# Four graph layers on one core: in the last layer, x of the next graph transposed by VectorE and SBUF-to-SBUF transfers

**Profile.** How to read it: one execution, slowest core, us unless ns; L and a number is a source line. 1 busy time by engine, 2 the same in 40 slices (tenths; PEclk the granted TensorE clock), 3 DMA queues, 4 the chain that set the end, 5 groups by cost and what they waited for, 6 DMA issues and landing times. The chain is left out here.

```text
span 1455.9 us, 27370 instructions
## 1 busy us (share of the span) xinstructions
PE 1404.2 (96%) x9876; PEld 1104.5 (76%) x9876; DVE 1029.7 (71%) x2044; ACT 877.6 (60%) x1568; POOL 310.7 (21%) x524
## 2 busy tenths in 40 slices
PE   6999999999999999999979878999999999999997
PEld 4899999988888888888868646666666666666665
DVE  5988888863332342252278687898989999999896
ACT  3666666662132141141143566898989898989896
POOL 2234333430010010020082014022221212121112
PEclk9999999999999999999999998999999999999999
DMA  7000000010000000000000005434251515152510
GB/s 235 1 1 1 0 0 0 0 40 0 1 1 0 0 0 0 0 0 0 0 1 1 0 0 116 120 67 135 55 150 41 153 38 152 38 152 59 140 32 16
DMA packets 39679, 63.59 MB, mean 44 GB/s; under 512 B 4896, under 2 KB 22688, under 8 KB 39584
## 3 DMA queue, kind: packets, MB, share of 16 engines
q1 hardware_dynamic: 39072, 61.29, 16.1%
q0 software_dynamic: 512, 1.05, 0.4%
HBM read 39.26 MB, written 18.87 MB: 40 GB/s over the span
## 5 line engine op out<-in xcount | busy, mean ns | idle before, releaser
L1772 DVE CUSTOM_DVE_ANT_0 l_e_s<-l_pS,keep_neg_a 128x1024 f32<-128x1024 f32 x256 | 311.4, 1217 | 19.0 <-PE l_pS L1619 18.8
L1707 ACT ACTIVATE l_e_s<-l_e_s,l_rmin 128x1024 f32<-128x1024 f32 x256 | 296.3, 1158 | 11.8 <-DVE l_rmin L1772 9.7
L1602 PEld LDWEIGHTS l_pE<-keep_ident,l_e_s 128*128 128x128 f32 x2048 | 222.1, 141 | 92.5 <-issue 80.4
L1602 PE MATMUL l_pE<-keep_ident,l_e_s 128*128 128x128 f32 x2048 | 280.7, 279 | 2.6 <-ACT l_et L1715 1.5
L1619 PE MATMUL l_pS<-l_k,l_q 128*128 128x512 f32 x512 | 191.9, 456 | 5.2 <-DMA l_q<-l_lo_s 5.2
L1715 ACT COPY l_et<-l_pE 128x512 f32<-128x512 f32 x256 | 148.8, 581 | 31.0 <-PE l_pE L1602 29.2
L1781 DVE COPY l_et<-l_pE 128x512 f32<-128x512 f32 x192 | 131.9, 687 | 17.1 <-PE l_pE L1602 17.0
L525 ACT ACTIVATE l_e_s<-l_e_s,l_rmin 128x1024 f32<-128x1024 f32 x64 | 73.8, 1153 | 113.2 <-DVE l_rmin L647 113.2
L1633 PE MATMUL l_pV<-l_et,l_v_n 128*32 128x256 f32 x2048 | 136.4, 385 | 0.0
L461 PEld LDWEIGHTS l_pV<-l_h_n,l_et 128*128 128x128 f32 x992 | 119.3, 191 | 7.3 <-DVE first_y L661 1.9
L461 PE MATMUL l_pV<-l_h_n,l_et 128*128 128x128 f32 x992 | 121.6, 276 | 0.3 <-DVE first_y L661 0.2
(11 more groups left out here) (259 smaller groups left out, 2775.6 us busy)
## 6 DMA issues: line engine op xcount, KB each, us to landing
l_k<-k_stage SPq DMA_DIRECT2D x28, 512.0 KB, 8.5
l_q<-q_stage SPq DMA_DIRECT2D x56, 256.0 KB, 5.2
keep_x_all<-in_x SPq DMA_DIRECT2D x8, 512.0 KB, 7.1
l_a_f<-in_adj SPq DMA_DIRECT2D x8, 512.0 KB, 10.5
out_x<-l_y SPq DMA_DIRECT2D x32, 128.0 KB, 1.9
k_stage<-l_hi_s SPq DMA_DIRECT2D x7, 512.0 KB, 2.7
k_stage<-l_lo_s SPq DMA_DIRECT2D x7, 512.0 KB, 3.6
q_stage<-l_hi_s SPq DMA_DIRECT2D x7, 512.0 KB, 2.7
```

The lines of the kernel that those rows point to most:

```text
L1602: last = nc.tensor.transpose(pE[k][:, j * P:(j + 1) * P], e_s[:, st % 4, (4 * k + j) * P:(4 * k + j + 1) * P], keep.ident[:])
L1707: nc.scalar.activation(e_s[:, st % 4, :], e_s[:, st % 4, :], ACT.Exp, bias=rmin[:, st:st + 1], scale=-1.0, accum_out=rsum[:, st // 8, st % ...
L1772: nc.vector.tensor_tensor_reduce(out=e_s[:, st % 4, :], in0=pS[st % 2][:].rearrange("p a b -> p (a b)"), in1=keep.neg_a[:, 2 * ib + i2, :] ...
```

**Timings so far.**

| | before |
|---|---|
| median time, us (lowest to highest of 3) | 1457.15 (1456.96 to 1460.64) |
| the profiled execution's own time, us | 1457.73 |
| span of the profile, us | 1455.9 |
| PE busy, us (share) | 1404.2 (96%) |
| PEld busy | 1104.5 (76%) |
| DVE busy | 1029.7 (71%) |
| ACT busy | 877.6 (60%) |
| POOL busy | 310.7 (21%) |
| DMA | 39679 packets, 63.59 MB |

**Computes.**

```python
def _layernorm(x, axis=-1, eps=1e-05):
    m = jnp.mean(x, axis=axis, keepdims=True)
    v = jnp.var(x, axis=axis, keepdims=True)
    return (x - m) / jnp.sqrt(v + eps)
...
def _L3_gnn_ref(h, W, adj):                  # h 8x1024x128, W 128x384, adj 1024x1024
    B, N, IN_DIM, OUT_DIM, H = (2, 2048, 128, 128, 4)
    HEAD_DIM = OUT_DIM // H
    Bn, Nn, _ = h.shape
    qkv = h @ W
    qkv = qkv.reshape(Bn, Nn, 3, H, HEAD_DIM).transpose(2, 0, 3, 1, 4)
    q, k, v = (qkv[0], qkv[1], qkv[2])
    mask = jnp.where(adj == 0, -jnp.inf, 0.0)
    scores = jnp.einsum('bhid,bhjd->bhij', q, k) / np.sqrt(HEAD_DIM) + mask
    attn = jax.nn.softmax(scores, axis=-1)
    out = jnp.einsum('bhij,bhjd->bhid', attn, v)
    return out.transpose(0, 2, 1, 3).reshape(Bn, Nn, OUT_DIM)
x = _layernorm(x + _L0_gnn_ref(x, adj, ...), axis=-1)
x = _layernorm(x + _L1_gnn_ref(x, adj, adj, ...), axis=-1)
x = _layernorm(x + _L2_gnn_ref(x, adj, ...), axis=-1)
x = _layernorm(x + _L3_gnn_ref(x, L3_gnn_W, adj), axis=-1)
return x
```

**Change tried.** For every graph but the first, x is no longer copied by GpSimd and transposed by TensorE. At steps 3 and 4 VectorE transposes the 32x32 blocks of x of the next graph (`turn_blocks`), four tiles of nodes at a time, into `lo_s`, which must be free by then. SyncE then issues 16 transfers from SBUF to SBUF (`place_blocks`), one for each pair of a block row and a block column, which put the blocks where they belong in `xT`, in pieces of 128 bytes. TensorE waits for them before the K product of step 12. Graph 0 is made as before.

```diff
--- before.py
+++ after.py
@@ -1384,9 +1384,11 @@
     PW = 2 * P
     SCALE = float(HD) ** -0.5
     X, K, V, Q = range(4)
-    PREP = {10: (X, 0), 11: (X, 1), 12: (K, 0), 13: (K, 1), 20: (Q, 0), 21: (Q, 1), 22: (V, 0), 23: (V, 1)}
+    PREP = {3: (X, 0), 4: (X, 1), 12: (K, 0), 13: (K, 1), 20: (Q, 0), 21: (Q, 1), 22: (V, 0), 23: (V, 1)}
     ORDER = list(PREP.values())
     NP = len(ORDER)
+    MADE = sum(kind != X for kind, n in ORDER)
+    PLACED = 16 * (P // 32) ** 2
     BOTH = range(1, STEPS, 4)
     ATTEND = {0: [0, 1], 2: [2, 3], 4: [4, 5], 6: [6, 7]}
     LOADS = 16 * 4
@@ -1422,14 +1424,14 @@
 
         START = [p_prep[:], pE[0][:], pE[1][:], pV[:]] * 2
         s = {n: m.sem(n) for n in (
-            "x_cur", "x_ps", "x_left", "hi_done", "k_out", "q_out", "kq_in", "q_in1", "first_k0", "first_k1", "first_k2", "first_k3",
+            "xT_in", "x_ps", "x_left", "hi_done", "k_out", "q_out", "kq_in", "q_in1", "first_k0", "first_k1", "first_k2", "first_k3",
             "first_q0", "first_q1", "first_q2", "first_q3",
             "s_ps", "l_done", "e_done", "et_ps0", "et_ps1", "et_done0", "et_done1", "v_ps", "oT_done", "o_ps",
             "rinv_done", "turned_left", "y_done", "out_done0", "out_done1",
             "z_act", "first_dve", "z_ps", "y2_done")}
         s["passed"] = passed
 
-        CREDIT = {"l_done": 2, "et_ps1": 4, "et_done0": 1, "et_done1": 1, "v_ps": 2, "x_cur": 1, "oT_done": 1, "o_ps": 2, "x_left": 1,
+        CREDIT = {"l_done": 2, "et_ps1": 4, "et_done0": 1, "et_done1": 1, "v_ps": 2, "oT_done": 1, "o_ps": 2, "x_left": 1,
                   "out_done0": 16, "out_done1": 16}
         block = ctx.enter_context(nc.Block())
 
@@ -1460,6 +1462,16 @@
             def stage(dst, sem, parts):
                 for k, src in enumerate(parts):
                     sp.dma_start(dst[k], as_f32(src)).then_inc(s[sem], 16)
+
+            def place_blocks(b):
+
+                done(sp, "x_left", b * NP + ORDER.index((X, 1)) + 1)
+                sp.sem_inc(s["passed"], 1)
+                turned = as_f32(lo_s[:]).rearrange("p (q t c) -> p q t c", q=4, c=32)
+                placed = xT[:].rearrange("p (t q c) -> p t q c", q=4, c=32)
+                for g in range(4):
+                    for q in range(4):
+                        sp.dma_start(placed[32 * q:32 * q + 32, :, g, :], turned[32 * g:32 * g + 32, q, :, :]).then_inc(s["xT_in"], 16)
 
             def stage_k(b):
 
@@ -1501,6 +1513,8 @@
             def step(at, st):
                 if (behind := at(st - 15)) and behind[2] % 8 == 7:
                     store(behind[0], behind[2] // 8)
+                if PREP.get(st) == (X, 1) and (later := at(st + STEPS)):
+                    place_blocks(later[0])
                 if st == 14 and (later := at(st + STEPS)):
                     stage_k(later[0])
                     stack_k(later[0], later[1])
@@ -1542,16 +1556,7 @@
                 stack_first(pool, q_parts, q4, h, slice(0, BANK), f"first_q{h}")
             norm2.normalise_by_pool(nc, pool, x[:, 1], 0, range(NT))
 
-            def take_x(b, par):
-
-                pool.wait_ge(norm2.normed, b * NT)
-                if not isinstance(b, int) or b > 1:
-                    pool.wait_ge(s["v_ps"], (b - 1) * PAIRS + CREDIT["v_ps"])
-                nc.gpsimd.tensor_copy(v_n[par][:].rearrange("p t c -> p (t c)"), keep.x_all[:, bass.ds(b * BC, BC)]).then_inc(s["x_cur"], 1)
-
             def step(at, st):
-                if st == 8 and (later := at(STEPS)):
-                    take_x(later[0], later[1])
                 if (behind := at(st - 14)) and behind[2] % 8 == 7:
                     n, v = behind[0] * PAIRS + behind[2] // 8, behind[2] // 8
                     norm.pool(nc, pool, y[:, v % 2], y[:, v % 2], n, v % 2)
@@ -1568,7 +1573,7 @@
             def prepare(b, par, kind, n):
                 j = ORDER.index((kind, n))
                 start = isinstance(b, int) and b == 0
-                pX, x_t = (START[j], keep.x_all[:, 0:BC].rearrange("p (t c) -> p t c", c=C)) if start else (p_prep, v_n[par])
+                pX = START[j] if start else p_prep
                 if start and kind == X and n == 0:
                     pe.wait_ge(norm1.normed, NT // 2)
                 elif start and kind == X:
@@ -1576,15 +1581,15 @@
                 elif start:
                     done(pe, "x_left", max(n + 1, j - 3))
                 else:
-                    if j == 0:
-                        pe.wait_ge(s["x_cur"], b + 1)
+                    if (kind, n) == (K, 0):
+                        pe.wait_ge(s["xT_in"], PLACED * b)
                     free(pe, "x_left", b * NP + j)
                 turned = (b - 1) * PAIRS + list(PREP)[j] // 8 - 1
                 if not isinstance(turned, int) or turned > 0:
                     pe.wait_ge(s["turned_left"], turned)
                 if kind == X:
                     for t in range(4):
-                        last = nc.tensor.transpose(pX[:, t * P:(t + 1) * P], x_t[:, 4 * n + t, :], keep.ident[:])
+                        last = nc.tensor.transpose(pX[:, t * P:(t + 1) * P], x[:, 0, 4 * n + t, :], keep.ident[:])
                 elif kind == V:
                     for t in range(4):
                         at = (4 * n + t) * P
@@ -1648,7 +1653,7 @@
             def step(at, st):
                 if now := at(st):
                     turn(*now)
-                if st in PREP and (later := at(st + STEPS)):
+                if st in PREP and PREP[st][0] != X and (later := at(st + STEPS)):
                     prepare(later[0], later[1], *PREP[st])
                 if ahead := at(st + 3):
                     scores(*ahead)
@@ -1693,7 +1698,7 @@
                     act.wait_ge(s["k_out"], 32 * b)
                 if (kind, n) == (V, 0) and start:
                     done(act, "x_left", ORDER.index((V, 0)))
-                act.wait_ge(s["x_ps"], b * NP + ORDER.index((kind, n)) + 1)
+                act.wait_ge(s["x_ps"], b * MADE + ORDER.index((kind, n)) + 1)
                 hi = first_k[0] if start and kind == K else hi_s
                 if kind == X:
                     nc.scalar.copy(xT[:, part], pX[:]).then_inc(s["x_left"], 1)
@@ -1754,7 +1759,24 @@
 
         @block.vector
         def _(dve):
+            def turn_blocks(b, half):
+
+                if half == 0:
+                    if b == 1:
+                        first_stacked(dve, range(NH))
+                        dve.wait_ge(s["q_in1"], LOADS * NH)
+                    else:
+                        dve.wait_ge(s["q_out"], 32 * (b - 1))
+                    done(dve, "x_left", b * NP)
+                    dve.wait_ge(norm2.normed, b * NT)
+                    dve.sem_inc(s["passed"], 1)
+                tiles = slice(half * NT // HALVES, (half + 1) * NT // HALVES)
+                turned = as_f32(lo_s[:]).rearrange("p (q t c) -> p t q c", q=4, c=32)
+                nc.vector.transpose(turned[:, tiles], x[:, b, tiles, :].rearrange("p t c -> p (t c)")).then_inc(s["x_left"], 1)
+
             def prepare(b, par, kind, n):
+                if kind == X and not (isinstance(b, int) and b == 0):
+                    turn_blocks(b, n)
                 if kind in (K, Q):
                     part = slice(n * BANK, (n + 1) * BANK)
                     start = isinstance(b, int) and b == 0
```

**Outcome.** Run time went up by 0.53%.

| | before | after |
|---|---|---|
| median time, us | 1457.95 (6 executions) | 1464.88 (6 executions) |
| ratio, 95% interval | | 1.0053, 1.0036 to 1.0070 |
| span of the profile, us | 1455.9 | 1462.7 |
| PE busy, us | 1404.2 | 1402.4 |
| DVE busy, us | 1029.7 | 1036.0 |

A forecast was written before the change was run, and what follows sets the result against it. It took TensorE to set the pace in the last layer, 79.82 of 80.00 us busy. Sum: 1457.15 - 6 (TensorE's transposes) + 7.3 (wait for `lo_s`) + 1 (VectorE's block transposes) = 1459.5 us, range 1452 to 1473.

The forecast's parts named there:

- the band of 0.3%: Whole kernel: time within 0.3% of the kernel before, chance 0.46; faster by more 0.14, slower by more 0.40.
- One-time wait for `lo_s`: Graph 1's first block transpose waits for every first stacking of q; VectorE stands until about 907.4, 7.3 us on the path.
- TensorE's gain: Eight transposes a graph leave TensorE: 0.85 us a graph, about 6 us over seven graphs.
- VectorE's transposes: Two block transposes a graph beside the finishing of a pair, about 0.65 us each; slack on average, 1 us allowed in all.
- Placement just in time: Each graph, VectorE's step 4 to K product: 14.5 us available; data 7.7 us, issues 10 us, plus landing.

**Why the prediction was right about the direction and low on the loss.**

The forecast was 1459.5 us, about 2 us slower than before. Measured were 1464.88 us, about 7 us slower, within the stated range of 1452 to 1473 and outside the band of 0.3% that the forecast called likeliest. The main cause is a wait that occurs once. The new first step, a block transpose by VectorE, overwrites `lo_s`, the tile from which the first copies of q are still being read, and VectorE stood 7.56 us until they had landed. The forecast had this wait; its sum was too small by the terms below.

- **One-time wait for `lo_s`: right.** The forecast put it at 7.3 us on the path. VectorE stood 7.56 us and TensorE, behind it, 8.14. (The forecast's own terms, issue from 903.90 for 1.90 us and 2 us to land, add up to 907.8 and 7.7 us; it said 907.4. Either is near what was measured.) With graph 1 alone made the old way the kernel takes 1457.09 us, ratio 1.0000 (0.9990 to 1.0009), against 1.0053 with the whole change, and the stretch from the first row minimum to step 17 of graph 0 takes 36.71 us again instead of 45.47. With only the wait taken away (the blocks of graph 1 turned into a free tile) it takes 41.10 us and the kernel 1461.48 us, ratio 1.0032 (1.0019 to 1.0045): half of the loss goes, and another wait comes up behind it (last point).
- **After the wait: left out.** TensorE came back at half its full clock (granted 0.50 from 904 to 914 us, 1.00 in the 4 us before the stall). The products of step 8 come 9.53 us later, counted from the first row minimum (29.45 us against 19.92). Of this 7.56 are the wait. The other 1.97 are the two block transposes and the slow clock together. If the transposes cost their 0.62 us each in full, 0.7 are left for the clock; this split is an estimate.
- **TensorE's gain: right in size.** Forecast were 0.85 us a graph from the eight transposes that leave TensorE. With the block transposes of graphs 2 to 7 left out, so that nothing is paid for the gain, a graph takes 69.24 us against 70.07 before: 0.83, or 0.80 on average over the six later graphs.
- **VectorE's transposes: the term that was mis-sized.** The forecast allowed 1 us in all for the two block transposes a graph. Each took 0.70 us, near the 0.65 that was forecast, but they cost 0.63 us a graph (69.87 with them, 69.24 without), 3.9 us over six graphs (419.53 against 415.66), and by the estimate above 1.2 us in graph 0: about 5 us in place of 1. They are followed by the statistics of a pair, in steps in which VectorE had been 10.42 of 11.03 us busy before the change and was 10.89 after it; the slack of a mean over 32 steps is at other steps. The forecast gain of 6 us shrank to about 1.3 (0.8 in graph 0 and 0.52 in the six others).
- **Placement just in time: right after graph 1, for another reason than its data.** The 16 issues of a later graph took 11 us, and a transfer landed 2.0 us after its issue (median): issued from 1119.68 to 1130.71, landed by about 1132.7, needed at 1133.65, where TensorE did not wait. The DMA engines were busy for 0.27 of those 11.03 us, about 3 us; the forecast's 7.7 us for the data was too high, and its 10 us for the issues, near 11, set the time. With the placement left out the kernel took 1456.17 us against 1457.09 with it, and 69.88 us a graph against 69.87. For graph 1 the margin wasn't there once VectorE no longer stood: SyncE's copies of q delayed the placement by 2.7 us, TensorE waited 2.63 us for it and ran on at half clock. In the changed kernel the stall itself hid this.

The account for graph 0 is +7.56 (wait), +1.24 (block transposes), +0.7 (slow clock, which is what was left over) and -0.8 (TensorE's transposes), 8.7 in all. The six other graphs give -0.5. That is 8.2 us, within the measured ratio's 5.2 to 10.2 us; the medians differ by 6.9.

**What to carry to other kernels.**

Before a buffer is reused, list who still reads it at the first pass, not only in the steady state: here a 7.6 us wait on copies that are long gone in every later graph cost more than the 6 us that seven graphs could give back. And when work moves from a full engine to one with slack, look for the slack in the very steps where it lands: VectorE was 91% busy on average and 94% busy (10.42 of 11.03 us) in the steps that got the new work. Taking one wait away shows the next one in line, so read which transfer and which queue would have been late behind it.

**What was not expected of the hardware.**

- Pieces of 128 bytes between places in SBUF cost little. 16 transfers of 32 KB with 256 pieces each took 0.61 us each to issue (median), against 0.59 for a copy of 64 KB in pieces of 2 KB. They landed after a median of 2.0 us, and the DMA share was 0.27 during the issuing. The number of issues set the 11 us, not the bytes. The Trainium skill, DMA: Bandwidth & Descriptors, section "Why small descriptors are slow (HBM only)", says that transfers from SBUF to SBUF are spared the penalty of small descriptors; the trace agrees, in so far as issues and not data set the pace.
- A block transpose of 128x512 f32 took 0.70 us, a copy of the same size from PSUM 0.69. The Trainium skill, VectorE: DVE Perf Modes, section "The three transpose paths", lists TensorE for a full 128x128 into PSUM and says that VectorE turns 32x32 blocks independently. The trace agrees: VectorE turned the blocks, and 16 transfers a graph had to place them. They cost nothing measurable (69.88 us a graph without them, 69.87 with them), and what decided was which engine was full at that step.
- Eight idle microseconds of TensorE cost more than eight. The granted clock was 0.50, the 1.2 GHz level, until about 914 us, and eight transposes that otherwise take 0.85 us to the next start took 1.56 (910.53 to 912.09). After 2.63 us of waiting, with the blocks of graph 1 turned into a free tile, the granted clock was 0.50 from 920 to 922 us too, and a stretch of 2.42 us took 3.92.
